# Eight layers on one core: constants and weights loaded ahead, and a small in-projection that runs two batches ahead

**Profile.** The page is one execution under the profiler, slowest core; times in us unless marked ns, Lnnn a source line. Parts: engine busy times, 40 slices in busy tenths (PEclk is TensorE's granted clock), DMA queues, the critical chain, the costliest instruction groups (busy, mean ns, idle before and its releaser), DMA issues. The chain is left out here.

```text
span 4114.7 us, 57764 instructions
## 1 busy us (share of the span) xinstructions
PE 3392.2 (82%) x18344; PEld 2100.2 (51%) x18344; DVE 3022.4 (73%) x7017; ACT 2469.5 (60%) x4537; POOL 1173.2 (29%) x920
## 2 busy tenths in 40 slices
PE   4888888687955999999999995799279999857875
PEld 2555555465742555555554543577156666533433
DVE  4999999665874777777777763488458888658985
ACT  1888888534732655656555652477069999743324
POOL 1000000034421565665666663634100000000111
PEclk8999999978976999999999996899589999978877
DMA  3222221112426666667666640233232222200000
GB/s 118 51 49 47 50 41 24 29 49 99 141 96 93 85 89 83 92 84 90 84 88 84 88 63 9 77 129 122 81 93 47 33 41 46 37 27 1 0 1 27
DMA packets 215537, 265.93 MB, mean 65 GB/s; under 512 B 95632, under 2 KB 119505, under 8 KB 215110
## 3 DMA queue, kind: packets, MB, share of 16 engines
q1 hardware_dynamic: 205510, 241.25, 33.2%
q0 software_dynamic: 9728, 20.99, 1.5%
HBM read 103.36 MB, written 57.08 MB: 39 GB/s over the span
## 5 line engine op out<-in xcount | busy, mean ns | idle before, releaser
L1141 DVE TENSOR_REDUCE at_b_top<-ps 128x1 f32<-128x512 f32 x1024 | 661.6, 680 | 355.3 <-PE ps L901 354.2
L1030 ACT ACTIVATE at_b_e<-ps 128x512 f32<-128x512 f32 x1024 | 582.8, 598 | 475.3 <-PE ps L907 462.3
L573 ACT ACTIVATE at_a_e<-at_a_logits,at_a_neg_top 128x512 f32<-128x512 f32 x1024 | 656.0, 715 | 123.3 <-DVE at_a_neg_top L633 122.0
L800 POOL TENSOR_TENSOR at_b_e_pair<-at_b_e 128x1024 f32<-128x1024 f32 x256 | 603.5, 2377 | 402.7 <-PE ps L929 400.3
L497 PE MATMUL ps<-at_a_in_k,at_a_in_q 96*128 96x512 f32 x1024 | 477.0, 492 | 149.3 <-DVE at_a_clipped L601 117.6
L901 PE MATMUL ps<-at_b_k,at_b_q 96*128 96x512 f32 x1024 | 500.2, 492 | 41.8 <-DMA at_b_k<-at_b_k_hi 39.7
L566 ACT ACTIVATE at_a_eT<-ps 128x512 f32<-128x512 f32 x896 | 461.0, 588 | 0.7 <-PE ps L510 0.4
L907 PE MATMUL ps<-at_b_q,at_b_k 98*128 98x512 f32 x1024 | 427.1, 418 | 19.0 <-ACT at_b_e L1030 18.6
L629 DVE CUSTOM_DVE_ANT_0 at_a_logits<-ps,at_a_in_strip 128x512 f32<-128x512 f32 x512 | 340.5, 688 | 87.6 <-PE ps L497 35.6
L497 PEld LDWEIGHTS ps<-at_a_in_k,at_a_in_q 96*128 96x128 f32 x1024 | 185.4, 191 | 360.8 <-DVE at_a_clipped L601 207.7
L601 DVE TENSOR_SCALAR at_a_clipped<-ps 128x512 f32<-128x512 f32 x512 | 351.3, 686 | 24.0 <-PE ps L497 22.9
(11 more groups left out here) (330 smaller groups left out, 6230.6 us busy)
## 6 DMA issues: line engine op xcount, KB each, us to landing
moe_stage<-in_moe_w SPq DMA_DIRECT2D x46, 768.0 KB, 4.2
at_b_q<-at_b_q_hi SPq DMA_DIRECT2D x128, 256.0 KB, 5.7
at_b_k<-at_b_k_hi SPq DMA_DIRECT2D x128, 256.0 KB, 7.5
at_b_q<-at_b_q_lo SPq DMA_DIRECT2D x64, 256.0 KB, 7.6
at_b_k<-at_b_k_lo SPq DMA_DIRECT2D x64, 256.0 KB, 8.0
slot_rows<-empty_slots SPq DMA_DIRECT2D x44, 288.0 KB, 4.8
moe_xg<-slot_rows SPq DMA_DIRECT2D x44, 288.0 KB, 4.5
at_a_in_q<-q_hi SPq DMA_DIRECT2D x128, 64.0 KB
```

The source lines that it names most:

```text
L573: act.activation(e[:, j, qb, :], logits[:, j % 2, qb, :], ACT.Exp, bias=neg_top[:, j % 2, qb:qb + 1]).then_inc(exp_done, 1)
L800: pool.tensor_tensor(e_pair[:, j, :, :], e[r][:, j, 0:2, :], e[r][:, j, 2:4, :], ALU.add).then_inc(pair_done, 1)
L1030: act.activation(e[r][:, j, b, :], g.ps[:, ST_BANK + b % 2, :], ACT.Exp).then_inc(exp_done, 1)
L1141: dve.tensor_reduce(top[:, t, j, qb:qb + 1], g.ps[:, bank, :], AX_X, ALU.max).then_inc(max_done, 1)
```

**Old kernel.**

| what | value |
|---|---|
| median of 3 runs | 4114.37 us (4114.18 to 4117.96) |
| profiled execution, its own time | 4116.48 us |
| profiled execution, span of the profile | 4114.7 us |
| mean granted TensorE clock | 0.919 of full speed |
| busy share PE, DVE, ACT, POOL | 82%, 73%, 60%, 29% |
| first in-projection, 24.3 to 92.3 us | 68.0 us |
| second in-projection, 2964.9 to 3033.2 us | 68.3 us |
| first integer feed-forward, 3616.9 to 3687.0 us | 70.1 us |
| linear attention, 3694.9 to 4026.8 us | 331.9 us |
| last feed-forward, 4035.0 to 4103.1 us | 68.1 us |

**Reference program.**

```
x = x + attn_a0(layernorm(x))     # 16 heads of 8; k, v through a 32-wide latent; decay on the scores
x = x + moe(layernorm(x))
x = x + attn_b0(layernorm(x))     # 32 heads of 32
x = x + moe(layernorm(x))
x = x + attn_a1(layernorm(x))     # 16 heads of 8; a position bias on the logits
x = x + ffn(layernorm(x))         # integer weights * 1/127: down(silu(gate(x)) * up(x)), 384 wide
x = x + lin(layernorm(x))         # linear attention with decays, a layer norm of its own at the end
x = x + ffn(layernorm(x))         # the same integer weights again
```

**Patch.** It has four parts.

1. `LinearConstants` holds the constants of the linear attention in buffers that are opened ahead of the first integer feed-forward. Their thirteen loads are issued there by SyncE, behind the load of the feed-forward's weights; GpSimd does the two memsets there. The linear attention only waits for counts that are already full.
2. The converted weights `w` of the integer feed-forward are a buffer that stays open through the linear attention. The last feed-forward has no load and no conversion of them.
3. `project_small` runs two batches ahead: VectorE normalises batch n + 2 ahead of the remainders of batch n, into a ring of two. The k product waits for k's remainder alone, the q product for q's, v for v's copy. The stack loads are issued after the stores of batches 4 and 5. In `a0` the fold comes behind the first transposes.
4. `hi` and `lo` now lie in `eT_even`, the attention's buffer for even groups. The waits for all stores leave the end of `project_small`: SyncE waits for them at the start of `attend_small`, and ScalarE and VectorE before the first write to `eT_even`, at group 2.

The core of the diff:

```diff
@@ project_small
-        xn = ph.sb("xn", [P, TB, DM])
+        xn = [ph.sb(f"xn{r}", [P, TB, DM]) for r in range(2)]
-        hi = [ph.sb(f"hi{r}", [P, 2, S], F32R) for r in range(2)]
-        lo = [ph.sb(f"lo{r}", [P, 2, S], F32R) for r in range(2)]
+        hi, lo, stored = ahead.hi, ahead.lo, ahead.stored
...
-                        if n in (5, 6):
+                        if n in (4, 5):
...
                 run_steps(sp, B, 2, step, U=2)
-                for r in range(2):
-                    sp.wait_ge(stored[r], 16 * 4 * B // 2)
...
-                        wait(dve, xp_ready, st.n(0) - 1)
-                        normalise(dve, g.x_all, g.mean_var, g.rstd, st.n(0), xn, xn_done)
-                    if st.has(1):
-                        n, r = st.n(1), st.slot(1, 2)
+                        wait(dve, xp_ready, st.n(0) - 2)
+                        normalise(dve, g.x_all, g.mean_var, g.rstd, st.n(0), xn[st.slot(0, 2)], xn_done)
+                    if st.has(2):
+                        n, r = st.n(2), st.slot(2, 2)
...
+                        wait(pe, lo_done, 2 * (n - 1) - 1)
+                        pe.matmul(bank_q, q_w, x_q[:], start=True, stop=True).then_inc(proj_done, 1)
                         wait(pe, lo_done, 2 * (n - 1))
+                        pe.matmul(bank_k, k_w, x[:], start=True, stop=True).then_inc(proj_done, 1)
                         wait(pe, v_done, n - 1)
-                        pe.matmul(bank_q, q_w, x_q[:], start=True, stop=True).then_inc(proj_done, 1)
-                        pe.matmul(bank_k, k_w, x[:], start=True, stop=True).then_inc(proj_done, 1)
@@ attend_small
+                for r in range(2):
+                    sp.wait_ge(ahead.stored[r], 16 * 4 * B // 2)
                 run_steps(sp, NG, 4, step, U=B)
...
+                        if kb == 0 and j == 0 and n == 2:
+
+                            for ring in range(2):
+                                act.wait_ge(ahead.stored[ring], 16 * 4 * B // 2)
@@ integer_swiglu
-                sp.dma_start(stage[:], packed[0]).then_inc(w_loaded, 16)
+                if first:
+                    sp.dma_start(stage[:], packed[0]).then_inc(w_loaded, 16)
+                    ahead.load(sp)
+                    sp.wait_ge(ahead.loaded, 16 * ahead.LOADS)
...
-                act.wait_ge(w_float, 1)
-                act.activation(w[:], stage_f[:], ACT.Copy).then_inc(w_done, 1)
+                if first:
+                    act.wait_ge(w_float, 1)
+                    act.activation(w[:], stage_f[:], ACT.Copy).then_inc(w_done, 1)
...
+                if first:
+                    ahead.zero(pool)
```

More of the change, by code:

```diff
@@ L202, in __init__ @@
         self.v_all = sb("v_all", [P, B, TB, DM])
+        self.eT_even = sb("eT_even", [P, HG, TB, S])
+        self.hi = [self.eT_even[:, r, 0:2, :].bitcast(F32R) for r in range(2)]
+        self.lo = [self.eT_even[:, r, 2:4, :].bitcast(F32R) for r in range(2)]
+        self.stored = [sem(f"stored{r}") for r in range(2)]
     def zero(self, pool):
@@ L240, in project_small @@
         fold_ready, fold_done = ph.sem("fold_ready"), ph.sem("fold_done")
-        stored = [ph.sem(f"stored{r}") for r in range(2)]
         sp_settled = ph.sem("sp_settled")
@@ L316, in fold, with turned @@
                         act.activation(dst, src, ACT.Copy).then_inc(fold_done, 1)
[L318 to L333 removed]
+                def turned(st):
+                    act.wait_ge(xp_ready, st.n(1))
+                    wait(act, proj_done, 3 * (st.n(1) - 2))
+                    ins = act.activation(xT[st.slot(1, 2)][:], bank_x, ACT.Copy)
+                    if not latent:
+                        ins = act.activation(xT_rev[st.slot(1, 2)][:], bank_rev, ACT.Copy)
+                    ins.then_inc(xT_done, 1)
+                def step(st):
+                    if st.has(1):
+                        turned(st)
+                        if latent and st.n(1) == 1:
+                            fold()
+                    if st.has(2):
+                        n, r = st.n(2), st.slot(2, 2)
+                        wait(act, stored[r], 16 * 4 * (st.use(2, 2) - 1))
                         for k, bank in enumerate((bank_q, bank_k)):
@@ L409, in attend_small @@
         e = ph.sb("e", [P, HG, TB, S])
-        eT = [ph.sb(f"eT_{r}", [P, HG, TB, S]) for r in range(2)]
+        eT = [ahead.eT_even, ph.sb("eT_odd", [P, HG, TB, S])]
         o_sb = ph.sb("o_sb", [P, S])
@@ L639, in copies @@
                             wait(dve, pv_done, n - 2)
+                        if j == 0 and n == 2:
+                            for ring in range(2):
+                                dve.wait_ge(ahead.stored[ring], 16 * 4 * B // 2)
                         dve.tensor_copy(eT[r][:, j, kb, :], g.ps[:, TR_BANK + kb, :]).then_inc(tr_read[kb], 1)
@@ L1232, in at, with __init__, zero, load @@
         return len(self.steps) * (n - 1) + self.steps.index(step) + 1
-def linear_attention(nc, g, name, d, gamma, beta_ln, stats):
+class LinearConstants:
+    LOADS = 13
+    def __init__(self, nc, stack, sems, d, gamma, beta):
+        sb = lambda k, shape: stack.enter_context(nc.sbuf_tensor(f"lin_in_{k}", shape, F32))
+        self.d, self.gamma, self.beta = d, gamma, beta
+        self.w = sb("w", [P, 12, P])
+        self.w_out = sb("w_out", [P, DM])
+        self.bout = sb("bout", [1, DM])
+        self.one_row = sb("one_row", [1, P])
+        self.bias = sb("bias", [P, 4])
+        self.rope = sb("rope", [P, 2, S])
+        self.to_c = sb("to_c", [P, 4, P])
+        self.to_m = sb("to_m", [P, 2, 64])
+        self.from_m = sb("from_m", [P, 2, 2, P])
+        self.gb = sb("gb", [P, 2, DM])
+        self.loaded = sems.enter_context(nc.semaphore("lin_in_loaded"))
+        self.zeroed = sems.enter_context(nc.semaphore("lin_in_zeroed"))
+    def zero(self, pool):
+        pool.memset(self.from_m[:], 0.0).then_inc(self.zeroed, 1)
+        pool.memset(self.one_row[:], 1.0).then_inc(self.zeroed, 1)
+    def load(self, sp):
+        d = self.d
+        for dst, src in ((self.w[:], d["w"]), (self.w_out[:], d["w_out"]), (self.bias[:, 0:2], d["bias"][:, 0:2]),
+                         (self.rope[:], d["rope"]), (self.to_c[:], d["to_c"]), (self.to_m[:], d["to_m"]),
+                         (self.bout[:], d["bout"][None, :]),
+                         (self.gb[:, 0, :], self.gamma[None, :].to_broadcast([P, DM])),
+                         (self.gb[:, 1, :], self.beta[None, :].to_broadcast([P, DM]))):
+            sp.dma_start(dst, src).then_inc(self.loaded, 16)
+        for h in range(2):
+            sp.dma_start(self.bias[64 * h:64 * (h + 1), 2:4], d["bias"][0:64, 2:4]).then_inc(self.loaded, 16)
+        sp.wait_ge(self.zeroed, 2)
+        for h in range(2):
+            sp.dma_start(self.from_m[64 * h:64 * (h + 1), h], d["from_m"][0:64]).then_inc(self.loaded, 16)
+def linear_attention(nc, g, name, ahead, stats):
     NP = 12
@@ L1740, in integer_swiglu @@
     with Phase(nc, name) as ph:
-        stage = ph.sb("stage", [P, W], I32)
-        stage_f = ph.sb("stage_f", [P, W])
-        w = ph.sb("w", [P, W], F32R)
+        first = ahead is not None
+        stage = ph.sb("stage", [P, W], I32) if first else None
+        stage_f = ph.sb("stage_f", [P, W]) if first else None
         shift = ph.sb("shift", [P, TILES])
@@ L1823, in _ @@
                         pe.wait_ge(x_lo_done, s - 1)
-                        if s - 1 == 1:
+                        if first and s - 1 == 1:
                             pe.wait_ge(w_done, 1)
@@ L2459, in row_stats_of, with quantised @@
             g.stats_ready = False
-        def quantised(k):
+        def quantised(k, w, ahead):
             name = f"ffn{k}"
```

110 lines of the change are left out of this document (39 added, 71 removed).

**Effect.** Run time went down by 1.1%.

The changed kernel takes **4072.22 us** (median of four runs, 4065.98 to 4075.64), the kernel before 4115.25 (4114.18 to 4117.96). The ratio is 0.9893, with a 95% interval of 0.9876 to 0.9910. The forecast was 4076.5 with a range of 4057 to 4091. In the experiments one of the ten executions of `tail_only` took 17074.8 us, in a slow state, and is in no comparison; no other execution of any kernel stands out.

A forecast was written before the change was run, and what follows sets the result against it. In the in-projections one chain round the engines was taken to bind, 5.4 us per batch, then awaited stores; elsewhere, loads. 13.7 + 12.6 + 9.4 + 2.6 - 0.5 = 37.8 us off 4114.4 gives 4076.5, range 4057 to 4091.

The forecast's parts named there:

- Period 3.5: First in-projection: TensorE's 3.3 us of work plus hand-overs set 3.5 us per batch; 4.3 in the second.
- From the q product of batch 4 to the first stack load: In-projections: the first group of stack loads is issued 5.2 us after batch 4's q product.
- From it to the rounding of batch 8: First in-projection: batch 6's stores, behind both load groups, land 21.2 us after the first group's issue; batch 8 waits.
- Opening of the attention at 78.6: First layer: the attention opens at 78.6 instead of 92.34, a gain of 13.7 us; second layer 12.6.
- Linear constants: Linear attention: with its loads gone, the first pass starts at about 3695.1 instead of 3704.50, gaining 9.4 us.
- Kept weights: Last feed-forward: without weight load and conversion, rounding of x starts at 4038.1 instead of 4040.70, gaining 2.6 us.
- The first feed-forward: The loads behind the weights' load may delay the weights: a cost of 0.5 us, bounds 0 and 9.4.
- The moved waits: Attention after each in-projection: the moved waits for stores cost nothing, covered by over 10 us of group 1.
- One: In-projections: stores get past the loads and TensorE sets the pace to the end; 56.8 us gained, 4057.5; chance 0.2.
- Two: In-projections: the pace hardly changes, only the awaited stores are gained there; 24 us in all, 4090.5; chance 0.15.
- Three: First feed-forward: its weights are held up by the loads behind them, up to 9.4 us; 4085.5; chance 0.07.
- Four: Second attention: TensorE loses clock; at 0.90, 48 us lost and a slower kernel, 4125; chance 0.03.

The follow-up runs named there:

- tail_only: The kernel before with only the linear constants loaded early and the feed-forward weights kept, in-projections as before; 4103.33 us.
- loads_last: The changed kernel with both groups of stack loads issued after batch 8's stores; 4067.69 us.
- act_late7: The changed kernel with group 1's stack loads issued by ScalarE on its own queue behind rounding batch 7, group 2's by SyncE in the attention; 4055.08 us.
- one_ahead: The changed kernel with the in-projection loops of before (one batch ahead), shared buffer and moved waits kept; 4089.71 us.
- act_late8: The changed kernel with group 1's stack loads issued by ScalarE on its own queue behind rounding batch 8, group 2's by SyncE in the attention; 4063.48 us.
- group2_late: The changed kernel with group 1's stack loads left in place and group 2's issued by SyncE in the attention; 4061.61 us.
- loads_split: The changed kernel with group 2's stack loads issued behind batch 8's stores instead of batch 5's; 4067.61 us.
- act_group1: The changed kernel with group 1's stack loads issued by ScalarE on its own queue behind rounding batch 5, group 2's by SyncE in the attention; 4057.27 us.

**Why the prediction was right.**

The mechanism is the one forecast: TensorE's own pace from batch 2, then a stall on stores that stand behind slow loads, then the attention. The sum, 37.8 us, was made against a profiled execution. The five stages gave 45.6 in one and 44.7 in the other, the medians differ by 43.0, and 4072.2 is 4.3 below the forecast. By its own steps, first layer, with the forecast's figure and then those of the two executions of the change:

- First q product at 34.5: 34.07 and 34.18.
- Second at 39.7: 38.08 and 39.59. In the first execution the clock rose earlier.
- Period 3.5: 3.05 in both. I took TensorE's 3.3 us from the earlier trace rows and added a hand-over; but v's products of one batch and the next transposes overlap at their ends, and there was no hand-over to add. Two periods make 0.9 us; in the second layer 3.94 for 4.3 makes 0.7.
- From the q product of batch 4 to the first stack load, 5.2: 6.0 and 6.3. This went the other way. One issue of a store on SyncE, k_hi's of batch 4, took 1.23 and 1.51 us there instead of 0.45. The prediction had no term for it.
- First stack load at 51.9: 50.16 and 51.94.
- From it to the rounding of batch 8, 21.2: 19.9 and 19.7, the largest miss that both executions share. In the second layer 20.3: 20.2 (2970.78 to 2991.00).
- From that rounding to the last store issued, 4.1: 4.1 (70.03 to 73.67 + 0.45). Closing 1.4: 1.3.
- Opening of the attention at 78.6: 75.4 and 77.0. So 16.9 and 15.3 us instead of 13.7. Second layer: 14.7 (the stage table gives 15.5 for the other execution) instead of 12.6; its second q product, 15.1 us after the stage's opening for 16.1, makes 1.0 of the 2.1 us between them.
- Linear constants, 9.4: 9.4 over the stage in both executions; the first pass came 9.3 earlier in it (0.3 after the opening for 9.6).
- Kept weights, 2.6: 2.6 at the opening, 2.8 over the stage.
- The first feed-forward, -0.5: +1.9 and +1.7. The loads behind the weights delayed nothing, so the 0.5 was a cost that did not come. The gain is the clock in the stage, for which the sum had no term.
- The moved waits, 0: the first attention is 1.5 us longer than before, but `tail_only`, which has the old waits, took 710.2 for it too; and in the first 50 us of either attention no engine's waits name a store.

One reading of the earlier trace rows was off by a batch: the q product at 67.68 is that of batch 6 and the normalisation at 66.02 that of batch 7 (the eighth and last q product starts at 78.55). The distances taken from these rows, 5.2 and 4.1 us, are the same for it. Its 5.4 us per batch is the period at the high clock only.

The rivals. *One* (TensorE sets the pace to the end) has its pace in `loads_last`, where batch 8 is rounded at 58.65 even earlier than its 60.7 + 1.1; but in the change's own order no store got past the loads. `act_late7` comes to 4055 with group 1 moved behind batch 7 and group 2 into the attention. *Two* (only the awaited stores are gained) had a gain of 24 us; `one_ahead`, which is that case built, gained 21 (4111.1 to 4089.7); the change had 43. *Three* (the weights held up) is out by the 3.7 to 4.1 us from issue to conversion, with and without the loads. *Four* (the second attention loses clock): its granted clock is 0.98, as in the earlier trace rows, and from its first instruction on VectorE to the row statistics behind it pass 577.5 us, 576.4 before. The rule of the Trainium skill weighed in the prediction (an engine takes its descriptors in ring order, DMA: Bandwidth & Descriptors, section Queues, rings and completion order) agrees with the traces: a group ahead of the stores costs 5.8 us in their queue and 3.1 in another. What no run settles is how the rest of the cost beside the stores divides between engines occupied and ScalarE's issuing.

In the profiled pair the gain is 7.8 us larger than foreseen: 3.1 and 2.1 us in the two in-projections, 2.4 in the first feed-forward, 0.2 in the last. Inside the first in-projection a part cancels: the 0.8 to 1.1 us of the slow issue hide most of what the shorter period gave. And 2.4 us, those of the clock in the feed-forward and the cost that did not come, are luck: nothing in the prediction stands for them.

**What to carry to other kernels.**

When a pipeline is made faster, ask which slow transfers used to be covered by its slowness, and put them where nothing waits behind them. Here that took three moves; the gains on before, each against the runs beside it: the change 41.5 to 43.0 us, group 2 into the attention 49.5, group 1 to another queue 53.8, and there behind batch 7 59.3. A stage that ends at a barrier also ends behind every DMA issue of the engine that arrives last. A table of stage lengths from two executions of the same kernel tells which differences between two kernels' traces are no effect of the edit. And times in two traces are compared from a point where both still do the same, not from the start: q of batch 2 alone is up to 1.6 us apart in these.

**What the hardware showed that I had not expected.**

**The same stage has two lengths.** Either expert layer takes 404.6 to 406.4 us in most executions and 401 in some: the second one in the change's profiled execution, in `loads_last` (401.1) and `act_late8` (401.2), the first one in `group2_late` (401.0). Of thirteen profiled executions none had both. The second layer in the change, in `loads_split` and in the kernel before:

```profile
2505.70:2906.90 401.20, 313.45 (x1420) 242.16 (x1420) 281.46 (x565) 204.93 (x379) 155.83 (x158) 0.87 0.29 99
```
```profile
2508.80:2913.80 405.00, 317.23 (x1420) 245.61 (x1420) 281.56 (x566) 205.00 (x379) 155.99 (x158) 0.86 0.29 98
```
```profile
2523.20:2928.70 405.50, 317.87 (x1420) 246.12 (x1420) 281.39 (x565) 204.98 (x379) 155.69 (x158) 0.86 0.29 98
```

The matmuls are the same 1420, TensorE is busy 3.8 us less in the shorter stage, and its granted clock is 0.87 for 0.86. So the clock may carry it, but what decides where it rises stays open. It accounts for 4.3 of the 7.5 us by which the profiled pair differs more than the medians.

**Issuing costs the issuer.** SyncE needs 0.30 to 0.45 us for each DMA in these rows, and up to 1.7 us for single stores in the two-ahead kernels (k_hi's of batch 4: 1.23 us in the change, 1.70 in `act_group1`); in the one-ahead kernels no store's issue takes over 0.5. That the queue is then full of stores fits this, but is not shown.

**A late opening of the clock costs a stage 2 to 3 us.** The linear attention was 324.0 to 324.7 or 327.1 us long, the first feed-forward 69.2 to 70.5 or 72.0 to 72.4, with the same instructions on TensorE; in both pairs the longer one has it at its lower level for longer.
